# Sort, node counts and weights moved into the steps of the edge stage, with counts made from signs

## The diff under test

The block of the setup is gone; its work is done inside the block of the edge stage. What the first gather needs (indices, their transposes, `node_idx`) is done first. ScalarE issues the clearing of `agg` as 7 transfers in place of 49, once the small loads have landed. The sort runs on VectorE, nine compares in each of the steps 0 to 4 and one stretch between two transposes in each of the steps 5 to 18. The counts run in the steps 18 to 42: VectorE makes the high part's one-hots in 4 instructions per step, ScalarE makes 16 rows of signs of the low part per step, and TensorE multiplies them in 16 matmuls per step. The decoding and the node rows come in steps 23 and 44 to 46. In the first nine steps GpSimd only gathers; from then on it does up to two scatters per step until it is again two behind, and ten buffers hold sums in place of two.

```diff
+EARLY = [(k, j) for k in range(1, 10) for j in range(k - 1, -1, -1)]
+PER_STEP = 9
+TURN0 = len(EARLY) // PER_STEP
+TURNS = 14
+HIST0 = TURN0 + TURNS - 1
+GROUPS = 4
+HISTN = NHG // GROUPS
+NSUM = 10
+AHEAD = 9
...
+        summed = [sb(f"summed{i}", [128, Q, AW], F32, held) for i in range(NSUM)]
+        side = bank[7]
+        DECODE = HIST0 + 5
+        PREFIX = HIST0 + 1 + HISTN
...
             @block.gpsimd
...
+                    else:
+                        g.wait_ge(agg_zeroed, (NZ + 4) * 16)
...
+                g.wait_ge(key_set, 2)
+                put_away = 0
                 for s in range(NS):
                     if s >= 3:
                         g.wait_ge(turned, s - 2)
                     for j in range(Q):
                         g.indirect_dma_start(xs[s % 3][:, j, :], None, x[:, :], bass.IndirectOffsetOnAxis(
                             ap=node_idx[:, s * Q + j:s * Q + j + 1], axis=0)).then_inc(x_in[s % 3], 16)
+                    if s >= AHEAD and put_away < s - 2:
+                        scatter(put_away)
+                        put_away += 1
                     for j in range(Q):
                         c = NT + s * Q + j
                         g.indirect_dma_start(xd[s % 3][:, j, :], None, x[:, :], bass.IndirectOffsetOnAxis(
                             ap=node_idx[:, c:c + 1], axis=0)).then_inc(x_in[s % 3], 16)
-                    if s >= 2:
-                        scatter(s - 2)
+                    if s >= AHEAD and put_away <= s - 2:
+                        scatter(put_away)
+                        put_away += 1
...
             @block.tensor
...
+                def turn(q):
+                    k, a, n = turn_at(q)
+                    pe.wait_ge(srt_set, n)
+                    for i in range(4):
+                        c = slice(i * 128, (i + 1) * 128)
+                        t = pe.transpose(side[:, c], srt[a][:, c], ident[:, :])
+                    t.then_inc(srt_turned, 1)
+
+                def count(n):
+                    pe.wait_ge(hi_set, n + 1)
+                    pe.wait_ge(lo_set, (n + 1) * HG)
+                    for i in range(HG):
+                        t = pe.matmul(side[0:HI, :], hot_hi[n % HR][:, i, :], sign_lo[n % HR][:, i, :],
+                                      start=(n == 0 and i == 0), stop=(n == NHG - 1 and i == HG - 1))
+                    t.then_inc(counted, 1)
...
                     if s >= 1:
                         add_up(s - 1)
+                    if TURN0 - 1 <= s < TURN0 - 1 + TURNS:
+                        turn(s - TURN0 + 1)
+                    if HIST0 + 1 <= s <= HIST0 + HISTN:
+                        if s == HIST0 + 1:
+                            pe.wait_ge(srt_set, sort_before(17))
+                        for n in range((s - HIST0 - 1) * GROUPS, (s - HIST0) * GROUPS):
+                            count(n)
...
             @block.scalar
...
+                act.wait_ge(zero_set, 1)
+                act.wait_ge(rows_in, 96)
+                act.wait_ge(w_in, 96)
+                act.wait_ge(ends_in, 32)
+                for s in range(NZ):
+                    act.dma_start(agg[s * ZK * ZP * ZR:(s + 1) * ZK * ZP * ZR, :]
+                                  .rearrange("(b p r) w -> p b (r w)", p=ZP, r=ZR),
+                                  zero[:, :].unsqueeze(1).to_broadcast([ZP, ZK, ZR * AW])).then_inc(agg_zeroed, 16)
...
+                def signs(s, i0, i1):
+
+                    if not HIST0 <= s < HIST0 + HISTN:
+                        return
+                    for i in range(i0, i1):
+                        n = (s - HIST0) * GROUPS + i // HG
+                        c = n * HG + i % HG
+                        if i % HG == 0 and n >= HR:
+                            act.wait_ge(counted, n - HR + 1)
+                        act.activation(sign_lo[n % HR][:, i % HG, :], pos[0:EP, :], ACT.Sign, bias=lo_up[:, c:c + 1]
+                                       ).then_inc(lo_set, 1)
...
+                    signs(s, 0, 5)
                     act.wait_ge(neg_set, s + 1)
                     act.activation(ex[:, :], neg[:, :], ACT.Exp).then_inc(ex_set, 1)
+                    signs(s, 5, 11)
                     if s >= 1:
                         copy_sums(s - 1)
                     act.wait_ge(logit_set, s * Q + Q)
                     act.activation(att[:, :], logit[:, :], ACT.Tanh).then_inc(att_set, 1)
                     act.wait_ge(att_set, s + 1)
                     act.activation(exp_att[:, :], att[:, :], ACT.Exp).then_inc(exp_set, 1)
+                    signs(s, 11, 16)
...
             @block.vector
...
+                def sort_some(s):
+                    if s < TURN0:
+                        for k, j in EARLY[s * PER_STEP:(s + 1) * PER_STEP]:
+                            if j == k - 1:
+                                flip(k)
+                            compare((sort_at(k) + k - 1 - j) % 2, 2 ** j, sort_before(k) + FLIPS[k] + 2 * (k - 1 - j))
+                        if s == TURN0 - 1:
+                            flip(10)
+                        return
+                    q = s - TURN0
+                    k, a, n = turn_at(q)
+                    v.wait_ge(srt_turned, q + 1)
+                    v.tensor_copy(srt[1 - a][:, :], side[:, :]).then_inc(srt_set, 1)
+                    bits = range(k - 10, -1, -1) if q % 2 == 0 else range(8, -1, -1)
+                    for i, j in enumerate(bits):
+                        compare((1 - a + i) % 2, 2 ** j, n + 1 + 2 * i)
+                    if q % 2 == 1 and k < 16:
+                        flip(k + 1)
+
+                def high_parts(s):
+                    for n in range((s - HIST0) * GROUPS, (s - HIST0 + 1) * GROUPS):
+                        if n >= HR:
+                            v.wait_ge(counted, n - HR + 1)
+                        v.tensor_tensor(hot_hi[n % HR][:, :, :],
+                                        pos[0:EP, 0:HI].unsqueeze(1).to_broadcast([EP, HG, HI]),
+                                        hi_f[:, n * HG:(n + 1) * HG].unsqueeze(2).to_broadcast([EP, HG, HI]),
+                                        ALU.is_equal).then_inc(hi_set, 1)
...
+                    if s == 0:
+                        codes()
+                    if s < TURN0 + TURNS:
+                        sort_some(s)
+                    if HIST0 <= s < HIST0 + HISTN:
+                        high_parts(s)
+                    if s == DECODE:
+                        decode()
+                    if s == PREFIX:
+                        take_counts()
+                    if s == PREFIX + 1:
+                        chains()
+                        spans()
+                    if s == PREFIX + 2:
+                        rows_of_nodes()
                     v.wait_ge(mm_done, s + 1)
                     v.tensor_scalar(neg[:, :], b_h[:, :], 0.0, None, ALU.min).then_inc(neg_set, 1)
```

More of the change, by code:

```diff
@@ L26 @@
 ROWS = NS * ZP * ZR
+ZK = 7
+NZ = NS // ZK
+assert NZ * ZK == NS
 assert ROWS >= N + ST
@@ L50 @@
 NHG = 2 * EC // HG
+HR = 8
+CODES = 25
 R = 6
@@ L129, in build @@
         id_i = sb("id_i", [128, 2, EC], I32, held)
+        e_raw = sb("e_raw", [EP, EC, H], F32, held)
         edge_t = sb("edge_t", [EP, EC, 8], F32, held)
@@ L135, in build @@
         bit_i = sb("bit_i", [128, 8], I32, held)
-        pos_h = sb("pos_h", [128, ST], F16, held)
         part_of = sb("part_of", [EP, 2, 2 * EC], I32, held)
[L138 to L143, removed]
-        base_sb = sb("base_sb", [HI, 1], F32, held)
[L145 to L149, removed]
+        hi_f = sb("hi_f", [EP, 2 * EC], F32, held)
+        lo_up = sb("lo_up", [EP, 2 * EC], F32, held)
+        hot_hi = [sb(f"hot_hi{i}", [EP, HG, HI], F16, held) for i in range(HR)]
+        sign_lo = [sb(f"sign_lo{i}", [EP, HG, 512], F16, held) for i in range(HR)]
+        four = [t[0:HI, :, :].rearrange("p g l -> p (g l)") for t in sign_lo]
+        span_f, span_q, span_r = (four[i].bitcast(F32).rearrange("p (t l) -> p t l", t=2) for i in range(3))
+        span_i = four[3].bitcast(I32).rearrange("p (t l) -> p t l", t=2)
+        balance, cnt, cum = (four[4 + i][:, 0:1024].bitcast(F32) for i in range(3))
+        row_i = four[7][:, 0:1024].bitcast(I32)
+        base_sb = sb("base_sb", [HI, 1], F32, held)
         code = sb("code", [128, C], I32, held)
@@ L479, in build @@
-        held.close()
         earlier = sb("earlier", [128, NT], F32, held)
@@ L492, in build @@
         act_f = sb("act_f", [128, ST], F32, held)
-        prod = sb("prod", [128, ST], F32, held)
         mask = sb("mask", [128, Q], F32, held)
@@ L497, in build @@
         exp_att = sb("exp_att", [128, Q], F32, held)
-        summed = [sb(f"summed{i}", [128, Q, AW], F32, held) for i in range(2)]
+        summed = [sb(f"summed{i}", [128, Q, AW], F32, held) for i in range(NSUM)]
+        iota_done, pads_set, rows_in, ends_in, w_in, e_in_sem = (sem(n) for n in (
+            "iota_done", "pads_set", "rows_in", "ends_in", "w_in", "e_in_sem"))
```

(200 more changed lines are left out.)

385 lines of the change are left out of this document (80 added, 305 removed).

## What the kernel has to compute

```python
# layer 0: messages along the edges, summed per source node
ni, nj = x[src], x[tgt]
mask = (edge_attr[:, 0:1] < 8)
f = elu(concat([ni, nj, ni - nj, edge_attr[:, :65]]) @ Wf + bf) * mask
a = tanh((ni @ Wq) * (f @ Wk) * scale @ Wa)
s = exp(a) / exp(segment_sum(a, src))[src]
x = layernorm(x + ((x + segment_sum(s * f, src)) @ Wu + bu))
# layer 1: four hops over both directions of each edge, weights e / (sum of e per node)
k1 = f(x); k2 = f(x + k1/3); k3 = f(x + k2 - k1/3); k4 = f(x + k1 - k2 + k3)
x = layernorm(x + (x + 0.125 * (k1 + 3*(k2 + k3) + k4)))
```

## Where the time went without the edit

| what | value |
|---|---|
| median time of the runs | 5056.12 us |
| profiled execution, its own time | 5059.31 us |
| its span | 5057.2 us |
| busy share POOL / DVE / PE / ACT | 63% / 48% / 19% / 12% |
| GpSimd waits for the setup block until | 381.6 us |
| first instruction of GpSimd in the node stage | 1376.75 us |
| clearing of `agg`, 49 transfers, from issue | 2.41 us, for 86.27 us |
| copy of the row indices that the gather indices come from | 25.46 us |

### Its profile

One profiled execution on the slowest core, in us unless ns is written; L12 is line 12 of the kernel. 1 busy time (PEld: TensorE's weight loads), 2 busy tenths in 40 slices (PEclk: granted clock), 3 DMA queues, 4 the chain that ended last, 5 costly groups with the idle time before them and its releaser, 6 DMA issues. The chain is left out here.

```text
span 5057.2 us, 25791 instructions
## 1 busy us (share of the span) xinstructions
PE 963.4 (19%) x5636; PEld 788.4 (16%) x5636; DVE 2428.5 (48%) x7329; ACT 607.0 (12%) x1752; POOL 3171.3 (63%) x2952
## 2 busy tenths in 40 slices
PE   0354566665411016810000000000000000000000
PEld 0124555555400004510000000000000000000000
DVE  6993434344300007964554555555555555632333
ACT  0001111111100006820000000000000000003333
POOL 0006777777677770036776777767776776766765
PEclk9997777777755558965555555555555555555555
DMA  8002333333311115733333555545555444434544
GB/s 229 11 2 60 63 60 64 60 64 59 65 19 26 28 22 190 257 110 84 103 99 92 184 184 190 184 158 183 183 186 165 139 131 136 155 109 129 158 134 131
DMA packets 294505, 581.90 MB, mean 115 GB/s; under 512 B 118824, under 2 KB 147294, under 8 KB 294349
## 3 DMA queue, kind: packets, MB, share of 16 engines
q1 hardware_dynamic: 172669, 383.36, 22.2%
q0 software_dynamic: 116128, 169.55, 16.5%
q10 hardware_dynamic: 5552, 27.34, 1.6%
HBM read 332.26 MB, written 247.75 MB: 115 GB/s over the span
## 5 line engine op out<-in xcount | busy, mean ns | idle before, releaser
L1004 POOL DMA_INDIRECT gx<-u,far_row x1176 | 1278.9, 1087 | 405.2 <-issue 356.7
L1004 POOL DMA_INDIRECT gx<-x,far_i x392 | 402.9, 1028 | 443.7 <-POOLq L781 312.4
L1056 DVE SCALAR_TENSOR_TENSOR zt<-zt,cont 128x128 f32<-128x128 f32 x1564 | 551.4, 353 | 179.5 <-DVE zt L1056 51.8
L1128 POOL DMA_INDIRECT o_ag<-total,fin_idx x390 | 379.3, 973 | 177.6 <-issue 115.8
L800 POOL DMA_INDIRECT edge_s<-edge_d,edge_id x392 | 393.5, 1004 | 138.4 <-issue 129.5
L1046 DVE SCALAR_TENSOR_TENSOR zt<-gx,wt 128x1024 f32<-128x1024 f32 x147 | 180.2, 1226 | 608.6 <-DMA gx<-u,far_row 596.4
L552 POOL DMA_INDIRECT xs<-in_x_dram,node_idx x196 | 195.3, 996 | 441.0 <-POOLq L175 381.6
L1021 PE MATMUL bank<-zt,chain 128*128 128x128 f32 x8 | 3.2, 501 | 2279.0 <-DVE zt L1056 2279.0
L544 POOL DMA_INDIRECT agg<-summed,sc_idx x196 | 318.9, 1627 | 154.3 <-issue 121.6
L1021 PEld LDWEIGHTS bank<-zt,chain 128*128 128x128 f32 x8 | 2.0, 310 | 2279.9 <-DVE zt L1056 2279.9
L734 ACT ACTIVATE o_log_v<-o_mv,eps_t 128x6 f32<-128x6 f32 x66 | 19.7, 298 | 2096.1 <-issue 1789.8
(11 more groups left out here) (182 smaller groups left out, 3319.0 us busy)
## 6 DMA issues: line engine op xcount, KB each, us to landing
u<-us SPq DMA_DIRECT2D x147, 512.0 KB
total<-tn SPq DMA_DIRECT2D x147, 512.0 KB
tp<-total SPq DMA_DIRECT2D x98, 512.0 KB
agg<-zero ACTq DMA_DIRECT2D x49, 544.5 KB
ag<-agg SPq DMA_DIRECT2D x65, 396.0 KB
x<-normed SPq DMA_DIRECT2D x65, 387.0 KB
o_xc<-x SPq DMA_DIRECT2D x65, 387.0 KB
tp<-u SPq DMA_DIRECT2D x49, 512.0 KB
```

Source lines behind the costliest of these rows:

```text
L1004: g.indirect_dma_start(gx[b % 4][:, j * width:(j + 1) * width], None, source[:, :], bass.IndirectOffsetOnAxis(ap=idx[:, c:c + 1], axis=0)) ...
L1056: v.scalar_tensor_tensor(z[:, j, :], prev, cont[:, c:c + 1], z[:, j, :], ALU.mult, ALU.add).then_inc(run_set, 1)
L1128: g.indirect_dma_start(ag[s % 4][0:P, r, 0:D], None, total[2][:, :], bass.IndirectOffsetOnAxis(ap=at, axis=0)).then_inc(o_row[s % 4], 16)
```

## Expected

GpSimd's queue was taken to bound the edge stage: 20 + 995 + 55 us puts its end near 1070 us, some 307 earlier, with later stages unchanged. That gave 4748 us, range 4708 to 4800.

## Timing with the edit

Run time went down by 5.8%.

| | kernel before | changed kernel |
|---|---|---|
| median, us (8 runs each) | 5061.49 (5054.35 to 5077.97) | 4771.47 (4755.11 to 4785.9) |
| span of the profiled execution, us | 5057.2 | 4769.8 |
| first gather of the edge stage, us | 383.89 | 12.20 |
| first gather of the node stage, us | 1376.75 | 1087.45 |
| from there to the end, us | 3680.5 | 3682.4 |

The ratio of the times is 0.942, 95% interval 0.940 to 0.9439. The whole gain lies in front of the node stage: it begins 289.3 us sooner, and what follows takes as long as before.

The account below looks back on a forecast made before the run.

Parts of the forecast that it names:

- GpSimd bounds the edge stage, 19.5 us a step: Edge stage: GpSimd's gathers and scatters with their issue time fill 700.8 us for 36 steps, with no other wait.
- The way to the other side: Edge stage: busier VectorE and ScalarE lengthen all 49 steps to 27 us, ending near 5070 us; slower got 0.02.
- The start moves to about 20 us: Start of edge stage: GpSimd's 381.6 us wait for setup ends once the gather indices are there, estimated at 20 us.
- The moved work fits under 19.5 us a step: Edge-stage steps: with the moved work VectorE needs 17 us, TensorE 16.2 and ScalarE 13.4, all under GpSimd's 19.5.
- the 10 us put down for friction: Edge stage after the early steps: an allowance of 10 us for later friction.
- The prices: Moved counts, per step: sixteen signs at 630 ns add 10 us to ScalarE; sixteen matmuls at 108.7/400 add 4.3 to TensorE.
- A loss of 45 us in the first nine steps: First nine steps: VectorE's 17 us and the clearing outpace GpSimd's 10.4 us of gathers; with three buffers of lead, 45 us lost.
- The clearing shares the DMA engines: First nine steps: the table's clearing, 86 us, shares the DMA engines and helps set the pace.
- The old 995 us taken over whole: Edge stage: its old length, from 381.6 to 1376.75 us, was kept as 995 us in the sum.

## Looking back

### Why the prediction was nearly right, and which term was off

The main cause of the gain is that GpSimd's queue of gathers and scatters, which fills the edge stage, starts at 12.2 us in place of 383.9. Its own work is nearly the same before and after (951 and 961 us of busy and issue time), so the stage's end moves with its start, but for what is lost on the way: 371.7 us of earlier start less some 82 us make the 289.3 us that the node stage begins sooner, and the later stages take the same 3680 us.

Point by point:

- *GpSimd bounds the edge stage, 19.5 us a step.* Right. From about 208 us on it shows one wait of 8.5 us for sums, one of 2.6 us for a scatter's write to land, and otherwise next to nothing but "issue". The way to the other side that was named, steps of 27 us for a longer chain, did not come: in the stretch of the counts, where the engines had most to do, a step took 20.3 us.
- *The start moves to about 20 us.* It was 12.2 us, 8 us better: the small loads now land ahead of the clearing.
- *The moved work fits under 19.5 us a step.* Right in the main. Cutting the sort's compares out moved the node stage by only 11.6 us of some 1087. No run left the counts out; in their stretch a step took 20.3 us in place of 19.5, which over 25 steps is 20 us, and the scatters were the part that cost more. That the counts are the cause is not shown. In the whole stage GpSimd had 12.2 us more busy time and 2.5 us less issue time, against the 10 us put down for friction. The prices were close: a sign took 0.63 us of ScalarE's busy time, as was said (249.4 us for 395; each lasts 710 ns, and they overlap), and a matmul of the counts 0.23 us of TensorE's (91.0 us for 400) where 0.27 were said.
- *A loss of 45 us in the first nine steps.* This is the term that was mis-sized: 95.2 us were lost. What was named, VectorE's pace against gathers of 10.4 us, accounts for the smaller part, five waits of 27.6 us in all. VectorE ran there without a gap and took 15.6 to 16.4 us a step where 17 were said; with the sort's compares cut out a step still took 14.6 us, by the round through TensorE, VectorE and ScalarE, and GpSimd's waits for the transposes fell by 2.1 us only. The larger part, one wait of GpSimd of 67.58 us for its gather buffers to come free, was put at nothing. ScalarE makes it: it issues seven clearing transfers of 3811.5 KB and four short ones back to back, is held for 97.8 us in those issues, and makes its first copy at 111.36 us. With the same clearing issued one transfer per step, each large issue took 0.3 us, the first copy came at 33.66 us, and the node stage began 60.4 us sooner still (48.2 of it less waiting of GpSimd), at a ratio of 0.9313 to the kernel before in place of 0.942. The trace before had the sign of it. The prediction took the 86 us of the clearing as traffic in the DMA engines, but the row is one of ScalarE's own queue of issues (start, us, engine), and ScalarE had nothing else to do there; in the new order its copies stand behind it:

```profile
2.41 86.27 ACTq L239 DMA_DIRECT2D agg<-zero  x49
```

- *The clearing shares the DMA engines.* True but small: the rows of step 0 were there at 32.86 us, 20.7 us after the first gather, with the DMA engines busy for 96% of the time from 12 to 33 us; in the kernel before, with the clearing long done, they came 11.8 us after it. The Trainium skill, "DMA: Bandwidth & Descriptors", section "Queues, rings and completion order", says that each DMA engine takes turns between the queue rows that have work, a packet at a time; by that rule the gathers pass a long clearing, and the trace agrees: these rows were there at 32.86 us, while ScalarE went on issuing the clearing until 110 us.
- *The old 995 us taken over whole.* 22.0 of them were GpSimd's wait for the first sums, which the changed kernel does not have: it loses its early time ahead of the gathers instead. The sum counted both, and that made up for nearly half of what the loss of 45 us missed.

So the stage ended 17 us later than the sum said (1087.45 against 1070). 50 us too little were put down for the early loss; against that stand 8 for too late a start, 22 for old waits kept, and 2 for taking the length of the old wait, 381.6 us, as its end, which was 383.89. That the forecast, 4748 us, came so near the measured 4771.47 is in part luck: errors of 50 and 32 us went opposite ways. (By its own terms the sum is 5056.12 less 307, or 4749 us.)

Gathering nine steps ahead while the table is cleared brought little as built: with the scatters two steps behind from the start, the node stage began 10.0 us later and the ratio was 0.943, against 0.942.

### What to carry to other kernels

When a queue bounds a stage, count its own work and look for when it starts: moving other engines' work into its steps pays as much as its start moves, less what is lost on the way. Then look at each engine's first instruction in the new order, not only at its busy time. A compute engine that also issues large transfers was not free here while it issued them, for 97.8 us; handed out one at a time, where the engine had time between steps, the large ones held it for 0.3 us each.

### What the runs showed of the hardware that was not expected

The same DMA transfer held the engine that issued it for 0.3 us or for many, by what had been issued just before. Seven transfers of 3811.5 KB took a median of 14.3 us each to issue back to back, and 0.31 us when 15 to 24 us lay between them. Three transfers of 4 KB straight behind the seven took 18.7 us. In the kernel before, 49 transfers of 544.5 KB took 86.27 us in all. That the transfers still under way in the queue hold the next issue up would fit; no run isolates it.

In steady state GpSimd's steps before the change alternate between about 18 and 21 us: a pause of about 3 us, shown as "issue", stands ahead of the first scatter of every second step. In the counts' stretch it comes in most steps. What ends it was not isolated. The sum of "issue" time ahead of the 196 scatters was 121.6 us before, 122.1 in the changed kernel, and 110.8, 130.9 and 113.2 with the clearing issued by steps, with no run ahead, and with the sort's compares cut, one trace each; so differences of some 10 us in the stage's end are no more than this pause makes.
